# Graph layers on one core: where the small weights are loaded, and how row sums and the first slab's transfers are ordered

**Trace summary.** One profiled execution on the slowest core, in us unless ns is written; L12 is line 12 of the kernel. 1 busy time (PEld: TensorE's weight loads), 2 busy tenths in 40 slices (PEclk: granted clock), 3 DMA queues, 4 the chain that ended last, 5 costly groups with the idle time before them and its releaser, 6 DMA issues.

```text
span 1005.6 us, 7910 instructions
## 1 busy us (share of the span) xinstructions
PE 951.9 (95%) x2566; PEld 448.6 (45%) x2566; DVE 755.8 (75%) x1124; ACT 218.1 (22%) x805; POOL 173.6 (17%) x95
## 2 busy tenths in 40 slices
PE   3869999999999999999999999999969999999995
PEld 1324444444445455454554444444433444444442
DVE  2568799899977766777767777777768977887771
ACT  0354455655511101110111000000024211101101
POOL 1556577657400000000000000000012000000000
PEclk9989999999999999999999999999989999999998
DMA  9999999999999898988988999999982799999800
GB/s 235 273 340 294 314 314 319 285 265 310 286 342 276 271 296 258 273 260 270 299 248 277 316 294 298 309 307 305 312 265 86 241 333 317 309 295 291 283 0 21
DMA packets 156232, 273.68 MB, mean 272 GB/s; under 512 B 5760, under 2 KB 35360, under 8 KB 156192
## 3 DMA queue, kind: packets, MB, share of 16 engines
q1 hardware_dynamic: 81088, 137.90, 46.1%
q10 hardware_dynamic: 75040, 135.28, 43.1%
q0 software_dynamic: 64, 0.02, 0.0%
HBM read 271.07 MB, written 2.10 MB: 272 GB/s over the span
## 4 chain that ended last, share of the span: by engine, by line
PE 83%; SPq 6%; DMA 4%; DVE 4%; ACT 1%; issue 1%; POOL 0%; POOLq 0%; ACTq 0%; DVEq 0%
PE agg L699 78%; DMA raw<-in_adj 4%; SPq L232 3%; PE y L766 2%; DVE turned L539 2%; SPq L243 1%; PE y_own L782 1%; PE y_own L733 1%; PE y L764 1%; ACT projected L347 1%; DVE stats L597 0%; ACT odd L389 0%; PE own_turned L722 0%; PE rows_turned L774 0%; DVE newton L611 0%
## 5 line engine op out<-in xcount | busy, mean ns | idle before, releaser
L539 DVE STREAM_TRANSPOSE turned<-raw 128x1024 f32<-128x1024 f32 x512 | 622.7, 1234 | 204.9 <-PE agg L699 167.8
L699 PE MATMUL agg<-turned,odd 128*128 128x512 f32 x1024 | 448.6, 594 | 2.2 <-ACT odd L389 2.2
L699 PEld LDWEIGHTS agg<-turned,odd 128*128 128x128 f32 x1024 | 191.2, 191 | 227.9 <-issue 219.4
L699 PE MATMUL agg<-turned,even 128*128 128x512 f32 x512 | 230.1, 609 | 17.2 <-DVE turned L539 8.5
L699 PE MATMUL agg<-turned,projected 128*128 128x512 f32 x512 | 220.6, 592 | 0.0
L312 POOL TENSOR_TENSOR projected<-raw 128x1024 f32<-128x1024 f32 x64 | 148.9, 2361 | 98.9 <-ACT projected L347 60.4
L699 PEld LDWEIGHTS agg<-turned,even 128*128 128x128 f32 x512 | 98.8, 195 | 141.6 <-issue 114.9
L699 PEld LDWEIGHTS agg<-turned,projected 128*128 128x128 f32 x512 | 97.0, 190 | 120.5 <-issue 120.3
L347 ACT ACTIVATE projected<-projected 128x256 f32<-128x256 f32 x256 | 102.4, 401 | 16.5 <-issue 14.6
L335 POOL TENSOR_TENSOR even<-even,normed_t 128x512 f32<-128x512 f32 x8 | 10.1, 1263 | 501.7 <-ACT normed_t L425 501.7
L383 ACT ACTIVATE std<-var_eps 128x4 f32<-128x4 f32 x32 | 6.6, 205 | 219.8 <-DVE var_eps L605 219.4
(11 more groups left out here) (86 smaller groups left out, 298.5 us busy)
## 6 DMA issues: line engine op xcount, KB each, us to landing
raw<-in_adj ACTq DMA_DIRECT2D x118, 1024.0 KB, 15.4
raw<-in_adj SPq DMA_DIRECT2D x118, 1024.0 KB, 13.8
raw<-in_adj SPq DMA_DIRECT2D x20, 512.0 KB, 15.5
raw<-in_adj ACTq DMA_DIRECT2D x20, 512.0 KB, 15.3
out<-even SPq DMA_DIRECT2D x32, 64.0 KB, 13.8
even<-in_x SPq DMA_DIRECT2D x8, 128.0 KB, 12.2
even<-in_x ACTq DMA_DIRECT2D x8, 128.0 KB, 13.7
normed_t<-in_L_gnn_W SPq DMA_DIRECT2D x1, 128.0 KB, 9.3
```

What stands on the lines that cost most here:

```text
L539: done = nc.vector.transpose(turned[:, p % TURNED_RING].rearrange("p b (g r) -> p g b r", g=GROUPS), squares)
L699: last = nc.tensor.matmul(agg[:, k % 2, :], operand, turned[:, p % TURNED_RING, b, :], start=n == 0 and b == 0, stop=n == PAIRS - 1 and b ...
```

**Starting point.**

- median of 3 runs (lowest to highest): 1004.76 us (1004.64 to 1006.2)
- the profiled execution's own time: 1007.46 us
- span of that execution: 1005.6 us
- TensorE matmul busy (PE): 951.9 us, 95% of the span
- VectorE (DVE): 755.8 us, 75%
- ScalarE (ACT): 218.1 us, 22%
- GpSimd (POOL): 173.6 us, 17%
- DMA: 273.68 MB, mean 272 GB/s
- chain that ended last: PE 83%, SyncE's queue 6%, DMA 4%, DVE 4%, ACT 1%

**Task.**

```python
def _L0_gnn_ref(x, adj, kernel, bias, beta):
    inv_deg = 1.0 / (jnp.sum(adj, axis=1) + beta)
    agg = adj @ x + beta[:, None] * x
    return inv_deg[:, None] * agg @ kernel + bias
# L1: relu(concat(x, adj @ x) @ W.T + b)
# L2: leaky(batchnorm(adj @ (x @ W) + b))
# L3: x @ W_self + (adj @ x / clip(rowsum(adj), 1)) @ W_neigh
x = _layernorm(x + L0(x, adj)); x = _layernorm(x + L1(x, adj))
x = _layernorm(x + L2(x, adj)); x = _layernorm(x + L3(x, adj))
```

**Modification.** Of the ten small loads, two (`w0`, `bias0`) go to GpSimd's queue after the fold of slab 0, and eight to GpSimd's queue after chunks 2, 3 and 4; the TensorE transposition of `w1` and its copy move to the end of the first layer. ScalarE's loads of slabs 2 and 3 are issued one transfer at a time, each behind one quarter of the row sums of slab 0 and 1 (`loading=`). The transfers of slab 0 are split into two sets of eight row groups, first half first on SyncE's queue and second half first on ScalarE's. From chunk 1 on, ScalarE copies `agg`, then sums the rows of the chunk's first slab, then issues the next load; before, the copy came after those sums in chunk 1, and the load ahead of them in later chunks. In the first layer the degree matmuls are separated from the weight matmuls and come later, and so does the epilogue on VectorE. Cut to its core:

```diff
-CONSTANTS = 16 * 10
+FIRST_CONSTANTS, CONSTANTS = 16 * 2, 16 * 8
...
+DEGREE_EPILOGUE_AT = (12, 13, 14, 15)
...
-FIRST_WEIGHTS_AT, FIRST_EPILOGUE_AT = 6, (14, 15, 15, 15)
+FIRST_EPILOGUE_AT = (14, 15, 15, 15)
...
+FIRST_DEGREES_AT, DEGREES_AT = 6, 4
...
+        def row_sets(i, q):
+
+            if i:
+                return (slice(0, GROUPS),)
+            sets = (slice(0, GROUPS // 2), slice(GROUPS // 2, GROUPS))
+            return sets if q < 2 else sets[::-1]
+
+        def load_part(engine, i, q, h):
+
+            k, t = divmod(i, SLABS)
+            a, s = divmod(k % CHUNKS, BLOCK_SET)
+            half = slice(HALF * h, HALF * (h + 1))
+            for groups in row_sets(i, q):
+                engine.dma_start(raw[lanes(q), i % RAW_RING, groups, half],
+                                 adj_slabs[a, s, slab_part(k, t), q][:, groups, half],
+                                 ).then_inc(slab_loaded[i % RAW_RING] if h else half_loaded[i], 16)
...
                     for q in quadrants:
-                        engine.dma_start(raw[lanes(q), i % RAW_RING, :, half], adj_slabs[a, s, part, q][:, :, half],
-                                         ).then_inc(loaded, 16)
+                        load_part(engine, i, q, h)
...
-            engine.wait_ge(half_loaded[i], LOAD)
+            engine.wait_ge(half_loaded[i], LOAD if i else 2 * LOAD)
...
-            def load_constants():
-                sp.dma_start(w0[:, :], w_degree).then_inc(constants_loaded, 16)
-                sp.dma_start(bias0[:, 0, :], bias_degree.partition_broadcast(P)).then_inc(constants_loaded, 16)
-                sp.dma_start(w1, w_concat).then_inc(constants_loaded, 16)
...
-                if i == 1:
-                    load_constants()
...
+            def load_constants(c):
+                if c == 2:
+                    pool.dma_start(w1, w_concat).then_inc(constants_loaded, 16)
+                    pool.dma_start(bias1[:, 0, :], bias_concat.partition_broadcast(P)).then_inc(constants_loaded, 16)
+                    pool.dma_start(w2[:, :], w_batch).then_inc(constants_loaded, 16)
+                if c == 3:
+                    pool.dma_start(w3_self[:, :], w_self).then_inc(constants_loaded, 16)
+                    pool.dma_start(w3_neighbour[:, :], w_neighbour).then_inc(constants_loaded, 16)
+                if c == 4:
+                    for to, a in ((bias2, bias_batch), (gamma2, gamma), (beta2, shift_batch)):
+                        pool.dma_start(to[:, :], a.rearrange("(p a) -> p a", a=1)).then_inc(constants_loaded, 16)
+
+            fold_slab(0)
+            pool.dma_start(w0[:, :], w_degree).then_inc(first_constants_loaded, 16)
+            pool.dma_start(bias0[:, 0, :], bias_degree.partition_broadcast(P)).then_inc(first_constants_loaded, 16)
             for c in range(CHUNKS):
-                fold_slab(SLABS * c)
+                if c:
+                    fold_slab(SLABS * c)
                 fold_slab(SLABS * c + 1)
                 make_biased(c)
+                load_constants(c)
+            pool.wait_ge(constants_loaded, CONSTANTS)
...
-            def sum_rows(c, t):
+            def sum_rows(c, t, loading=None):
...
+                    if loading is not None:
+                        if f == 0 and loading >= RAW_RING:
+                            free_slab(act, loading)
+                        load_part(act, loading, 2 + f % 2, f // 2)
...
-            load(2)
-            sum_rows(0, 0)
-            load(3)
-            sum_rows(0, 1)
+            sum_rows(0, 0, loading=2)
+            sum_rows(0, 1, loading=3)
             load(4)
-
             for c in range(1, CHUNKS):
-                if c == 1:
-                    sum_rows(c, 0)
                 copy_agg(DEGREE, c - 1)
+                sum_rows(c, 0)
                 load(SLABS * c + 3)
                 copy_degrees(c - 1)
-                if c > 1:
-                    sum_rows(c, 0)
-                if c == 2:
-                    place_w1()
                 root(DEGREE, c - 1, (c - 1) % 2)
                 normalize(DEGREE, c - 1)
                 load(SLABS * c + 4)
                 sum_rows(c, 1)
+                if c == CHUNKS - 1:
+                    place_w1()
...
-                    behind = FIRST_EPILOGUE_AT if layer == DEGREE and c == 1 else EPILOGUE_AT
+                    behind = EPILOGUE_AT
+                    if last_layer == DEGREE:
+                        behind = DEGREE_EPILOGUE_AT if last_c else FIRST_EPILOGUE_AT
...
-                if layer == DEGREE:
-                    degrees(c)
...
-                    if layer == DEGREE and c == 1 and n == 7:
+                    if layer == DEGREE and c == CHUNKS - 2 and n == 7:
                         turn_w1()
-                    if last_c is not None and n == (FIRST_WEIGHTS_AT if layer == DEGREE and c == 1 else WEIGHTS_AT):
+                    if last_c is not None and n == WEIGHTS_AT:
                         weights(last_layer, last_c)
+                    if last_layer == DEGREE and n == (DEGREES_AT if last_c else FIRST_DEGREES_AT):
+                        degrees(last_c)
```

More of the change, by code:

```diff
@@ L180, in gnn_layers @@
         x_loaded = [[sem(f"x_loaded_{a}_{h}") for h in range(2)] for a in range(SLABS)]
-        loops_loaded, constants_loaded = sem("loops_loaded"), sem("constants_loaded")
+        loops_loaded = sem("loops_loaded")
+        first_constants_loaded, constants_loaded = sem("first_constants_loaded"), sem("constants_loaded")
         stored = sem("stored")
@@ L225, in load_slab @@
             a, s = divmod(k % CHUNKS, BLOCK_SET)
-            part = slab_part(k, t)
             if i <= HALVED:
                 for h in range(2):
-                    half = slice(HALF * h, HALF * (h + 1))
-                    loaded = slab_loaded[i % RAW_RING] if h else half_loaded[i]
                     for q in quadrants:
-                        engine.dma_start(raw[lanes(q), i % RAW_RING, :, half], adj_slabs[a, s, part, q][:, :, half],
-                                         ).then_inc(loaded, 16)
+                        load_part(engine, i, q, h)
                     if k == 0:
-                        load_x(engine, part, h, quadrants)
+                        load_x(engine, slab_part(k, t), h, quadrants)
             else:
                 for q in quadrants:
-                    engine.dma_start(raw[lanes(q), i % RAW_RING, :, :], adj_slabs[a, s, part, q],
+                    engine.dma_start(raw[lanes(q), i % RAW_RING, :, :], adj_slabs[a, s, t, q],
                                      ).then_inc(slab_loaded[i % RAW_RING], 16)
@@ L250, in whole_slab @@
                 half_slab(engine, i)
-            engine.wait_ge(slab_loaded[i % RAW_RING], LOAD * (i // RAW_RING + 1))
+            engine.wait_ge(slab_loaded[i % RAW_RING], LOAD * (i // RAW_RING + 1 + (i % RAW_RING == 0)))
         @block.sync
@@ L319, in make_biased @@
                             pool.wait_ge(x_loaded[a][h], LOAD)
-                    pool.wait_ge(constants_loaded, CONSTANTS)
+                    pool.wait_ge(first_constants_loaded, FIRST_CONSTANTS)
                 else:
@@ L758, in weights @@
                 else:
-                    pe.wait_ge(constants_loaded, CONSTANTS)
+                    pe.wait_ge(first_constants_loaded, FIRST_CONSTANTS)
                 if layer == CONCAT:
```

**Estimate beforehand.** TensorE's matmuls were taken to bound the kernel from 150 us on, so gains come earlier: 5 us (slab 2 hole) + 1 (clock) + 0.5 (slab 1 freed sooner, first slab's order) = 6.5 us, giving 998.3 us, range 991.5 to 1004.5.

**Outcome.** Change in run time: -0.31%.

The changed kernel took 1005.12 us (median of 20 runs, 1003.32 to 1007.04) and the kernel before, in runs beside it, 1008.39 us (1004.64 to 1012.47): a ratio of 0.9969, 95% interval 0.9959 to 0.9979. That is about 3 us faster. The profiled executions were 1003.78 us (span 1001.7 us) and 1007.46 us (span 1005.6 us).

The account below looks back on a forecast made before the run.

Parts of the forecast that it names:

- The hole at slab 2 should shrink by 5 us, and the clock loss by 1 us: At 50 to 65 us, earlier slab 2 data recovers 5 of 8.2 us lost and 1 of some 2 us clock loss.
- ScalarE's first-half transfers of slab 2 should go out some 2 to 5 us later: In ScalarE's queue, each issue behind a quarter of the row sums goes out 2 to 5 us later, setting slab 2's landing.
- The first slab's new order may gain up to 1 us at the start: At the start, slab 0's new order gains up to 1 us; with slab 1 freed sooner, 0.5 us together.
- The way to end slower: From chunk 2, loads behind whole row sums refill buffers later, opening TensorE holes: about 1010 us; chance of slower 0.11.
- the gain is whatever idle of TensorE disappears: Before 150 us, the gain equals TensorE idle removed, if DMA engines deliver data that much sooner; 6.5 us in all.

**Why the prediction was right in direction and wrong in size.**

The prediction was 998.3 us from 1004.76, that is 6.5 us or 0.65% less. Measured were 0.31% less and 1005.12 us, above its range of 991.5 to 1004.5 us. The kernel before itself ran at 1008.39 us beside it, 3.6 us above the three runs that the forecast started from; but the gain too, 3.3 us, is only half of what was forecast.

**What sets the outcome.** The data came about 10 us sooner, as hoped, and TensorE could not use it. The change put the first weight matmuls behind pair 1 of chunk 1 instead of pair 6. These matmuls multiply the finished sums of chunk 0 by the layer's weights. They need ScalarE's copy of chunk 0's sums, and that copy stood in ScalarE's program behind the four DMA issues of slab 4, which took 13.95 us. TensorE waited 14.7 us for it. This is shown: with the copy alone moved ahead of those issues the kernel took 999.71 us, 0.9915 of the kernel before, and with the first weight matmuls alone put back to pair 6 it took 1000.26 us, 0.9923, where the change took 0.9969. So the wait cost about 5 us of the gain. The place behind pair 6 is not safe by itself: with the ten small loads alone moved, and ScalarE's order and pair 6 as before, TensorE waited 13.27 us for the copy, which stood behind the row sums of slab 2 as well.

**The hole at slab 2 should shrink by 5 us, and the clock loss by 1 us.** This is the step that failed: the prediction took the 8.2 us for which TensorE stood still before slab 2 as a lack of data alone. As a statement on the data it was even too cautious: the first turn of slab 2 moved from 58.44 to 48.44 us, and the 8.2 us hole for that data went altogether; with the ten small loads alone moved it also fell to under 1 us. But the step took the end of the data's wait for the end of TensorE's wait. Another wait lay under it: the copy, which in the kernel before ran at 75.53 us and held TensorE up for only 2.04 us, since TensorE was late itself. In the changed kernel the idle time of the first 150 us was 33.0 us, against 32.7 us before, and the granted clock was 0.50 from 60 to 70 us, where it had been 0.65 and 0.67 from 55 to 65 us. With the copy alone ahead of the issues, the idle time up to chunk 2's weight matmuls fell from 33.0 to 26.9 us.

**ScalarE's first-half transfers of slab 2 should go out some 2 to 5 us later.** Not so. The first two transfers were issued at 32.56 and 33.46 us, against 31.74 us for the block of four: in the trace the issues overlap the sums ahead of them, which began at 32.53 us, instead of waiting for them to end. The interleaving had no measurable effect on the time either: with the copy ahead of slab 4's issues the kernel took 0.9915 of the kernel before with it and 0.9909 without it, which the intervals do not tell apart.

**The first slab's new order may gain up to 1 us at the start.** The first turn began at 15.76 us before and 15.77 us after, and with slab 0 in one set the changed kernel took 0.9975 of the kernel before, which the intervals do not tell from 0.9969.

**The way to end slower, that ScalarE's loads behind whole row sums would starve TensorE through the first layer.** It did not happen: from 70 to 150 us TensorE was busy throughout, and VectorE waited for raw data 0.7 us in all from 60 to 160 us.

**Where the 3 us come from.** The prediction held that the gain is whatever idle of TensorE disappears. In the two profiled executions none did: idle is 53.7 us before and 53.6 us after, and the 3.9 us are matmul time. Up to the weight matmuls of chunk 1 the change paid 2.5 us more idle for 2.4 us less matmul time (0.9 us of that is work that now comes later), and they begin at 98.46 us, no earlier than before. In the kernel before, matmuls ran at the low clock behind the hole (8 in the 5 us from 60 us, where 13 fit); in the changed kernel the low clock fell mostly on the time in which TensorE stood still. The lead arises between chunk 1 and chunk 2, by a second stall that the prediction never looked at and that two profiles of the kernel before show: slab 5 lands at 105.5 to 105.8 us, TensorE waits 1.8 us for row sums at 128 us, and the weight matmuls of chunk 2 follow those of chunk 1 by 32.0 to 32.1 us. With the change they follow by 28.80 us. In the profile of the kernel with the ten small loads alone moved they also follow by 28.80 us, and that kernel took 0.9945 of the kernel before, so this part is enough to remove the second stall. That it does so by the earlier issue of slab 5 (67.55 us with the change, 75.43 us before) is read from the traces; no run isolates it.

**What stays open.** Without the wait for the copy the gain was 0.8 to 0.9%, not the 1.5% that the length of the wait would give. Three kernels removed or shortened it (the copy moved ahead, the first weight matmuls at pair 6, and the copy ahead with ScalarE's loads in blocks again), and first waits of 0.75, 6.88 and 7.44 us gave times that the runs do not tell apart (999.71, 1000.26 and 998.86 us); in their profiles all reached chunk 1's weight matmuls at 93.4 to 94.3 us and waited there 1.4 to 2.0 us for the copy of chunk 1, behind the row sums of slab 3. That this next place in ScalarE's order is what holds all three is argued from their traces, not tried.

**What to carry to other kernels.**

When a hole has one named releaser, ask what would have held the engine next if that releaser had come at once: look up when every other operand of the next instructions is ready, above all those made by an engine that also issues DMAs. A copy that another engine needs goes ahead of DMA issues in program order: four issues took 13.95 us here, and moving the copy ahead of them won about 5 us. And a change that moves a consumer earlier (here pair 6 to pair 1) takes away the slack that hid a late producer.

**What the runs showed of the hardware that was not expected.**

Four DMA issues of 512 KB by ScalarE took 13.95 us in one profile and 14.77 and 14.83 us in two others, with nothing else of ScalarE's program done meanwhile: issuing held up the compute behind it. Busy DMA engines alone do not make an issue that long: in the kernel before, ScalarE's first two issues of slab 4, at 60.02 and 60.37 us, took 0.32 and 1.97 us while the DMA share was 1.10 as well. What decides between the two is not shown.

Some tiny VectorE instructions stretched beside GpSimd's folds. With the copy moved ahead, `clipped`, a tensor-scalar of 128x4, took 2.17 us (78.08 to 80.25 us) while GpSimd's four folds ran from 70.94 to 80.23 us, and 0.14 us in the changed kernel, at 80.75 us, when GpSimd was idle. The Trainium skill, "SBUF — State Buffer", section "SBUF: two separate sides", says that GpSimd and those VectorE instructions that run in a two-port mode or read two inputs from SBUF share a port pair as an exclusive lock, held for a whole instruction. The trace agrees: `degree`, which reads two inputs, took 1.53 us beside the folds and 0.13 us without them, `clipped` ended with the last fold, and the reciprocal between them, with one input, took 0.18 us beside the folds. Which mode an instruction ran in, no run shows.
